# Transposing the last keys of the first attention as full 128x128 blocks, with the order of all engines drawn anew

## The edit

In `keys`, the second transpose of each group reads all 128 rows of the second tile of keys and uses the whole identity, so that it writes 128 columns in place of 32. The two groups of a bank now lie 256 columns apart, not 160, and fill the 512 columns of the bank. `key_stacks` reads the same first 160 columns of each group from the new place. There are 16 such transposes in the kernel, 4 for each batch. All tables of order are replaced as well, for all engines and all stages; the number of pieces stays.

```diff
@@ key_stacks (ScalarE)
-                src = bank[6 + h][:, 0:2 * KW].rearrange("p (g k) -> p g k", g=2)
+                src = bank[6 + h].rearrange("p (g k) -> p g k", g=2)[:, :, 0:KW]
@@ keys (TensorE)
-                dst = bank[6 + h][:, 0:2 * KW].rearrange("p (g k) -> p g k", g=2)
+                dst = bank[6 + h].rearrange("p (g k) -> p g k", g=2)
                 for gg in range(2):
                     g = 2 * h + gg
                     src = KN[:, :, HG * g:HG * g + HG, :].rearrange("p t h c -> p t (h c)").bitcast(F32)
                     nc.tensor.transpose(dst[:, gg, 0:P], src[:, 0, :], ident)
-                    last = nc.tensor.transpose(dst[:, gg, P:KW], src[0:TP, 1, :], ident[0:TP, 0:TP])
+
+                    last = nc.tensor.transpose(dst[:, gg, P:2 * P], src[:, 1, :], ident)
@@ the tables of order, one line each of many
 PLAN_SP = {
...
-    "second_weights": [[14389, 14395, 28061, 38108, 39646, 41268]],
-    "load_context1": [[14407], [24876], [31482], [35078]],
+    "second_weights": [[14303, 20351, 37782, 38711, 38717, 39963]],
+    "load_context1": [[16834], [26161], [26783], [33821]],
...
 PLAN_POOL = {
...
-    "norm_d": [[30641, 30668], [35461, 35489], [44684, 44712], [49438, 49465]],
+    "norm_d": [[29339, 29366], [36087, 36369], [42404, 42431], [50460, 50487]],
...
 PLAN_ACT = {
...
-    "split1": [[17564, 36848, 39570, 40496, 42911]],
+    "split1": [[27086, 35745, 38880, 39905, 41282]],
```

More of the change, by code:

```diff
@@ L107 @@
 PLAN_SP = {
-    "constants": [[6, 1272, 10975]],
-    "load_x": [[0], [1040], [2704], [5590]],
-    "load_context": [[1260], [4711], [7811]],
-    "second_weights": [[14389, 14395, 28061, 38108, 39646, 41268]],
-    "load_context1": [[14407], [24876], [31482], [35078]],
[L113 to L117, removed]
[4 rows of a table removed]
+    "constants": [[6, 1275, 11710]],
+    "load_x": [[0], [1040], [2650], [5017]],
+    "load_context": [[1263], [4630], [7684]],
+    "second_weights": [[14303, 20351, 37782, 38711, 38717, 39963]],
+    "load_context1": [[16834], [26161], [26783], [33821]],
+    "store": [[45500], [51580], [56071], [57948]],
+    "spread_first": [[13525, 13768, 14309, 14837, 15446, 16068, 16828, 17426, 18206], [19410, 19652, 19658, 20345,
+        21231, 22039, 23071, 23897, 24761], [25564, 25806, 26155, 27395, 28207, 29137, 30071, 30734, 31637], [32995,
+        33830, 33836, 34351, 35302, 35988, 36923, 37776, 38705]],
+    "spread_second": [[38891, 39939, 39951, 39969, 39981, 40711, 40883, 41182, 41571, 41709, 41891, 42185, 42658,
[4 rows of a table added]
 }
@@ L124 @@
     "constants": [[0, 15, 32, 60, 289, 340, 368]],
[L125 to L135, removed]
-    "norm_d": [[30641, 30668], [35461, 35489], [44684, 44712], [49438, 49465]],
+    "norm_a": [[710, 737], [1760, 1787], [4261, 4288], [7424, 7452]],
+    "values": [[1888], [5018], [8123], [10920]],
+    "key_tails": [[1925, 1983], [4202, 5058], [7556, 7933], [9897, 10858]],
+    "norm_b": [[7992, 8019], [12392, 12419], [14863, 14891], [23197, 23224]],
+    "stage_b": [[14995, 15446, 16068, 16828, 17426, 18206, 18759, 19316], [20952, 21231, 22039, 23071, 25420, 25555,
+        25691, 26155], [27468, 28207, 30319, 30455, 30734, 31637, 32372, 32857], [35163, 36108, 36243, 36923, 37776,
+        39217, 39587, 40188]],
+    "split1": [[35289, 35847, 39343, 40314, 41383]],
+    "stage_c": [[19754, 19781, 23667, 23694, 24817, 24844, 25290, 26778, 26806], [26574, 26601, 30187, 30215, 32016,
+        32044, 32986, 33735, 33762], [33477, 33504, 36514, 36542, 38576, 38603, 39088, 40056, 40084], [40648, 40675,
+        44303, 44330, 46232, 46259, 47136, 48438, 48465]],
+    "norm_d": [[29339, 29366], [36087, 36369], [42404, 42431], [50460, 50487]],
 }
@@ L139 @@
     "warm_up": [[0, 18]],
[L140 to L145, removed]
@@ L146 @@
-    "group": [[2322, 2429, 2478, 2543, 2593, 2665, 3001], [2890, 3055, 3107, 3259, 3311, 3383, 3634], [3683, 3797,
[6 rows of a table removed]
[L153 to L156, removed]
[9 rows of a table removed]
-    "stage_c": [[18671, 19695, 20323, 20406, 20426, 20692, 20870, 21031], [27096, 27118, 27139, 27160, 27470, 28555],
-        [33978, 34000, 34021, 34042, 34340, 35280], [40073, 40096, 41062, 41083, 41372, 42859]],
@@ L168 @@
[L168 to L173, removed]
@@ L174 @@
-    "prepare_d": [[34947, 36069, 37753], [40444, 41985, 44926], [46139, 46320, 49178], [51071, 51475, 53224]],
-    "stage_d": [[39657, 40145, 40329, 40587, 40829, 41013, 41283, 41510, 41715, 42159, 42628, 43056, 43209, 43500,
[4 rows of a table removed]
+    "split0": [[2787, 3389, 4104, 6258, 6505, 7200, 7919, 8735]],
+    "prepare_a": [[1174], [2836], [5654], [8634]],
+    "query_stacks": [[1706, 1990, 2247, 3660], [4302, 5071, 5963, 6403], [7399, 8042, 8686, 9414], [10076, 10976,
+        11194, 12224]],
+    "key_stacks": [[1465, 1500, 1534, 1569, 1607, 1756, 1791, 1826], [3947, 3982, 4069, 4153, 4822, 4857, 4892, 4927],
+        [6365, 7096, 7131, 7166, 7779, 7814, 7849, 7884], [9470, 9504, 9539, 9848, 10652, 10739, 10774, 10809]],
@@ new lines @@
+    "group": [[2308, 2422, 2471, 2536, 2585, 2658, 2979], [2885, 3028, 3080, 3183, 3236, 3339, 3562], [3611, 3725,
[6 rows of a table added]
+    "output": [[5365], [8319], [11142], [14016]],
+    "prepare_b": [[11534, 12374, 13462], [14894, 18278, 19347], [22317, 23867, 25500], [28553, 30193, 32932]],
+    "base": [[14521], [20889], [27405], [35099]],
+    "gelus": [[13773, 13959, 14070, 14139, 14461, 14573, 14834, 14946, 15288, 15443, 15512, 15756, 15824, 16065, 16174,
[9 rows of a table added]
+    "stage_c": [[16122, 17325, 19890, 19913, 19934, 20187, 20362, 20451], [27063, 27176, 27196, 27217, 27454, 28724],
+        [33821, 33843, 33864, 33953, 34266, 34355], [40553, 40782, 41006, 41369, 41589, 43147]],
@@ new lines @@
+    "exps_c": [[20719, 21002, 21571, 21759], [27685, 27854, 28776, 28965], [34527, 34788, 35458, 35646], [42031, 42200,
+        42582, 42870]],
+    "moves_c": [[21547, 21825, 22050, 22462], [28602, 28694, 29279, 29421], [35076, 35712, 35832, 35963], [42767,
+        43117, 43336, 43480]],
+    "cross": [[22989, 23311, 23480, 23519, 23558, 24010, 25372], [29840, 30336, 30375, 30415, 30454, 31536, 32829],
+        [36778, 37381, 37550, 37589, 37628, 38056, 39213], [44050, 44405, 44573, 44612, 44652, 45607, 47407]],
@@ L180 @@
+    "prepare_d": [[35406, 36380, 38828], [41089, 42247, 45144], [45794, 46427, 49399], [51545, 51992, 53404]],
+    "stage_d": [[39992, 40319, 40503, 40733, 40956, 41230, 41641, 41816, 41979, 42400, 42938, 43232, 43431, 43819,
[4 rows of a table added]
 }
 PLAN_DVE = {
-    "constants": [[0, 1037, 1125, 1138, 1211, 1256, 1264, 1272, 16849, 16862]],
-    "normalised": [[581, 672, 844, 863, 882, 906, 925, 976], [1689, 1779, 2102, 2215, 2235, 2357, 2376, 2504], [3660,
-        3750, 3923, 4016, 4088, 4267, 4995, 5527], [7331, 7422, 7594, 7681, 7700, 7812, 8123, 8180]],
@@ L185 @@
[L185 to L190, removed]
-        ],
@@ L192 @@
-    "biased": [[720], [2632], [3485], [6714]],
-    "split0": [[4393, 5060, 5120, 5180, 6053, 9119, 9485, 10904]],
-    "maxima": [[1834, 1873, 1927, 1965, 2026, 2064, 2119, 2158, 2208, 2227], [2248, 2319, 2427, 2466, 2555, 2594, 2692,
[9 rows of a table removed]
-    "normalise": [[3224, 3246], [3776, 3799], [4540, 4563], [5240, 5267], [6191, 6392], [7010, 7032], [7688, 7716],
-        [8254, 8276], [9331, 9353], [9985, 10007], [10742, 10764], [11178, 11200], [12121, 12166], [12748, 12770],
-        [13274, 13321], [13946, 13968]],
@@ L207 @@
-    "output": [[5659], [8646], [11540], [14317]],
-    "norm_b": [[5871, 5961, 7940, 8417, 9799, 10819, 10963, 11676], [13048, 13138, 13311, 13340, 13359, 13384, 13988,
-        14377], [16980, 18121, 20232, 20251, 20270, 20295, 21389, 21440], [24867, 24958, 26346, 26671, 27250, 27659,
-        27685, 27891]],
-    "halves_b": [[13165, 13390], [17168, 18147], [22787, 23754], [30632, 30679]],
-    "routing": [[12153, 12372, 12412, 12422, 12564, 12657, 13015, 13035], [16896, 16918, 16958, 16968, 17137, 17159,
-        17203, 17223], [24553, 24591, 24631, 24641, 25393, 25468, 25490, 25684], [30104, 30126, 30166, 30667, 30741,
-        31086, 31910, 31931]],
@@ L215 @@
-    "stage_b": [[14873, 15495, 16027, 16786, 17439, 18061, 18786, 19270, 19569], [20070, 21330, 22072, 23191, 23820,
-        24798, 25408, 25965, 26286], [27053, 27983, 28872, 30044, 30757, 31404, 32318, 32801, 33088], [33887, 35000,
-        35703, 36900, 37990, 38463, 39198, 39956, 40273]],
-    "norm_c": [[19641, 19732, 19996, 20014, 20033, 20058, 20130, 20181], [26358, 26448, 26621, 26639, 26658, 26683,
-        26702, 26803], [33160, 33250, 33423, 33442, 33551, 33575, 33779, 33830], [40402, 40493, 40665, 40684, 40703,
-        40759, 40841, 40892]],
@@ L221 @@
-    "maxima_c": [[20977, 21009, 21040, 21053, 21084, 21130, 21492, 21523, 21582, 21594, 21626, 21698], [27583, 27615,
```

(131 more changed lines are left out.)

## What the kernel has to compute

```python
def _L0_xattn_ref(q, k, v, attention_mask, Wq, bq, Wk, bk, Wv, bv, Wo, bo):
    ...
    qm = _split_heads(q @ Wq.T + bq)
    km = _split_heads(k @ Wk.T + bk)
    vm = _split_heads(v @ Wv.T + bv)
    scores = jnp.einsum('bnlh,bnph->bnlp', qm, km) / np.sqrt(HEAD_DIM).astype(np.float32)
    mask = attention_mask[:, None, None, :]
    scores = jnp.where(mask, scores, MASK_FILL)
    attn = jax.nn.softmax(scores, axis=-1)
    out = jnp.einsum('bnlp,bnph->bnlh', attn, vm)
    ...
x = x + _L0_xattn_ref(_layernorm(x, axis=-1), ctx_1024, ctx_1024, mask_BxS2_bf1, ...)
x = x + _L0_ffn_ref(_layernorm(x, axis=-1), ...)      # 8 experts, top 2
x = x + _L1_xattn_ref(_layernorm(x, axis=-1), ctx_1024, ...)
x = x + _L1_ffn_ref(_layernorm(x, axis=-1), ...)      # 32 experts, top 6, and a shared one
```

## The kernel as it stood

| | before |
|---|---|
| median of 3 runs | 597.2 us (596.64 to 597.66) |
| the profiled execution | 596.67 us, span 594.9 us |
| TensorE busy with matmuls | 569.7 us, 96% of the span, 2,512 instructions |
| TensorE weight loads | 374.7 us, 63% |
| VectorE | 401.7 us, 68% |
| ScalarE | 322.5 us, 54% |
| GpSimd | 105.4 us, 18% |
| mean granted TensorE clock | 0.997 |

### One profiled run, no edit

The page is one execution under the profiler, slowest core; times in us unless marked ns, Lnnn a source line. Parts: engine busy times, 40 slices in busy tenths (PEclk is TensorE's granted clock), DMA queues, the critical chain, the costliest instruction groups (busy, mean ns, idle before and its releaser), DMA issues.

```text
span 594.9 us, 8098 instructions
## 1 busy us (share of the span) xinstructions
PE 569.7 (96%) x2512; PEld 374.7 (63%) x2512; DVE 401.7 (68%) x1265; ACT 322.5 (54%) x566; POOL 105.4 (18%) x120
## 2 busy tenths in 40 slices
PE   4899999999999999999999899999899999999997
PEld 3556666665566667656676466666666676666664
DVE  6888989774132344666637585777889999768564
ACT  1587688766454476644855348745292542342321
POOL 3111110000111311242202432126201110100000
PEclk9999999999999999999999999999899999999999
DMA  4400000300311100101111011061321233341431
GB/s 119 195 15 10 18 10 2 105 39 19 107 36 35 54 20 19 36 28 54 60 31 44 14 42 44 1 199 39 122 75 51 90 119 98 111 138 62 143 120 56
DMA packets 23306, 38.35 MB, mean 64 GB/s; under 512 B 3776, under 2 KB 9536, under 8 KB 22880
## 3 DMA queue, kind: packets, MB, share of 16 engines
q1 hardware_dynamic: 22832, 37.44, 19.9%
q10 hardware_dynamic: 432, 0.40, 0.2%
HBM read 36.45 MB, written 1.38 MB: 64 GB/s over the span
## 4 chain that ended last, share of the span: by engine, by line
PE 80%; DVE 10%; ACT 4%; issue 2%; POOL 2%; DMA 1%; DVEq 0%; POOLq 0%; ACTq 0%
PE ps L1681 16%; PE ps L1493 9%; PE ps L1495 9%; PE ps L1851 9%; PE ps L1494 9%; PE ps L1488 3%; PE ps L1568 3%; PE ps L1588 3%; PE ps L1500 3%; PE ps L1603 2%; PE ps L1600 2%; PE ps L1758 1%; PE ps L1738 1%; DVE NM L1156 1%; PE ps L1530 1%
## 5 line engine op out<-in xcount | busy, mean ns | idle before, releaser
L1493 PE MATMUL ps<-xThi,w1s 128*128 128x512 f32 x256 | 147.5, 576 | 2.9 <-DVE h L1445 2.6
L911 ACT ACTIVATE h<-ps,early 128x512 f32<-128x512 f32 x128 | 86.7, 687 | 88.8 <-PE ps L1495 68.9
L1681 PE MATMUL ps<-h,w2s 128*128 128x512 f32 x256 | 122.5, 594 | 3.3 <-DVE ty L1245 3.2
L1495 PE MATMUL ps<-xTlo,w1s 128*128 128x512 f32 x256 | 101.4, 396 | 0.0
L1494 PE MATMUL ps<-xThi,w1s 128*128 128x512 f32 x256 | 100.9, 394 | 0.0
L1002 ACT ACTIVATE s<-ps 128x512 f32<-128x512 f32 x68 | 40.7, 598 | 95.4 <-PE ps L1495 93.8
L1493 PEld LDWEIGHTS ps<-xThi,w1s 128*128 128x128 f32 x256 | 48.5, 190 | 37.3 <-issue 18.2
L1681 PEld LDWEIGHTS ps<-h,w2s 128*128 128x128 f32 x256 | 46.2, 189 | 35.5 <-issue 23.8
L1494 PEld LDWEIGHTS ps<-xThi,w1s 128*128 128x128 f32 x256 | 48.7, 190 | 28.6 <-issue 24.3
L776 POOL TENSOR_TENSOR acc_o<-acc_o,ty 128x512 f32<-128x512 f32 x32 | 41.9, 1310 | 140.2 <-DVE ty L1245 115.7
L1445 DVE TENSOR_TENSOR h<-s,ps 128x512 f32<-128x512 f32 x68 | 46.5, 684 | 28.2 <-PE ps L1495 21.0
(11 more groups left out here) (264 smaller groups left out, 889.6 us busy)
## 6 DMA issues: line engine op xcount, KB each, us to landing
CB<-ct_rows SPq DMA_DIRECT2D x128, 128.0 KB, 2.9
WB<-wt_rows SPq DMA_DIRECT2D x32, 256.0 KB, 3.2
w2s<-w_dram SPq DMA_DIRECT2D x2, 2048.0 KB, 8.5
raw<-gu_dram SPq DMA_DIRECT2D x4, 512.0 KB, 3.8
x_in<-x_dram SPq DMA_DIRECT2D x4, 256.0 KB, 2.9
w2s<-dn_dram SPq DMA_DIRECT2D x1, 1024.0 KB, 5.7
out_dram<-ty SPq DMA_DIRECT2D x4, 256.0 KB, 2.9
late<-late_dram SPq DMA_DIRECT2D x1, 608.5 KB, 7.5
```

Of the source, the lines that this page charges most:

```text
L911: nc.scalar.activation(h32[:, c % HR, :], bank[c % 2], ACT.Gelu, bias=b1T[:, c:c + 1]).then_inc(b_gelu.sem, 1)
L1493: M(dst, w[0], xThi[:, x, :], start=start, stop=False)
L1495: return M(dst, w[0], xTlo[:, x, :], start=False, stop=stop)
L1681: M(bank[2], w2s[:, c * P:(c + 1) * P], h32[:, c % HR, :], start=(c % 4 == 0), stop=(c % 4 == 3)).then_inc(b_y.sem, 1)
```

## Measured

The edit hardly moved the run time (-0.42%).

| | before | after |
|---|---|---|
| median of 18 runs | 596.97 us (595.67 to 598.34) | 594.68 us (592.75 to 596.05) |
| ratio | | 0.9958, 95% interval 0.9947 to 0.9969 |
| span of the profiled execution | 594.9 us | 592.9 us |

The kernel is faster by 0.42%, 2.5 us.

A forecast was written before the change was run, and what follows sets the result against it. The prediction took TensorE, busy for 96% of the span, to bound the kernel. From 597.2 us it took 2.7 us for the transposes, added 0.3 us for waits and 0.6 us for the order: 595.4 us, range 592.6 to 599.6 us.

The forecast's parts named there:

- the 32-row shape holds its weight load back: Key transposes, first attention: the change of shape delays the 32-row one's weight load, idle for 0.18 us; this goes away.
- a full transpose is not dearer: Key transposes, first attention: four full ones take 0.44 us of TensorE's stream, against 0.81 us for full and 32-row in turn.
- ScalarE's copies cost the same: First attention: ScalarE's copies read the same 160 columns per group as before, at unchanged cost.
- The term of 0.37 us saved in each half: First attention after the first batch: 0.37 us less for each of six halves of the keys, 2.2 us.
- The term for the first batch, 0.5 us: First batch, where ScalarE waits 3.27 us for these transposes: their end comes some 0.5 us earlier, an estimate.
- 0.3 us for waits: Of the 2.7 us saved by the transposes, 0.3 us was allowed to go to waits for other engines.
- there is less to win than to lose: New order, all stages: known TensorE waits after the attention are small (3.2 us for VectorE), so 0.6 us was added.
- strongest way to the other side: Later stages: two and a half more 2.1 us waits, 5.3 us, less 2.4 us saved, give 600.1 us; slower had 0.25.

## Review

### Why the prediction was right, and where its terms were not

The prediction was 595.4 us from 597.2 us, with 55% for faster. Measured was a ratio of 0.9958 (0.9947 to 0.9969), 594.68 us. The direction held, and the size came near, 2.5 us less where 1.8 us less was forecast. But one of its steps, the loss that the order of the rest was to bring, did not come, and a part of the gain from the shape was put too high.

**The main cause: the steps between 128 and 32 rows of the array.** A half of the keys is the four transposes that fill one bank; a corner is one of the transposes with 32 rows and 32 columns of before, a full one has 128 of both. The prediction said that the 32-row shape holds its weight load back and that a full transpose is not dearer. This held, and so did its step that ScalarE's copies cost the same: 426 ns each on average, before and with the shape changed alone. Before, the transposes of the keys alternated between the two shapes, and each step cost 0.17 to 0.26 us from start to start, the half 0.81 us to the next matmul; with four full ones the starts lie 0.11 us apart. When the same four were only put in the sequence full, full, corner, corner, the corner behind a corner cost 0.06 us and only the steps between the shapes stayed at 0.18 and 0.20 us; six halves took 3.56 us in place of 4.86 us. When the corner was made of all 128 rows with the same 32 columns, no load of the four waited, and the six halves again took 3.56 us (the kernel's time, 0.9992 with an interval of 0.9973 to 1.0012, could not confirm that). So the number of rows makes the gap, and not the number of columns. With the shape changed alone the kernel took 0.9972 of the time before (0.9953 to 0.9991), 1.7 us less, two thirds of the whole by the central values and between 0.5 and 2.8 us by the interval.

The Trainium skill, TensorEngine Tiling (Array Packing), section Key Properties, says: "Mode switching requires drain: Changing tiling mode (not just tile) drains the TensorE". The traces agree: before the first corner behind two full transposes the loads stood idle for 0.17 us, and before none of four full ones in a row. That the gap is such a drain is an inference from this; the runs show the step between row counts as its condition, not what the engine does in it.

**The term of 0.37 us saved in each half was too high.** The prediction let four full transposes take 0.44 us of TensorE's time in place of 0.81 us. The transposes alone are even shorter, 0.35 us where nothing is waited for. But in the kernel with the shape changed alone, up to 0.71 us pass to the next matmul. In one half a wait of 0.19 us for ScalarE's copy of the queries, hidden before, comes to light. In the two longest (0.71 and 0.66 us) the load of the next product stands idle for 0.32 and 0.28 us without a cause that the trace names, and this stays open. The mean saving was 0.27 us for each of the six, 1.6 us and not 2.2 us. The term for the first batch, 0.5 us, was the right size for the transposes themselves (2.60 us to 2.07 us), but only 0.25 us of it reached TensorE's next matmuls, which wait for ScalarE's copies there. Together that is 1.9 us, where the prediction had 2.4 us, already less 0.3 us for waits. In the profiled execution 1.5 us of it were left at the end of the first attention.

**The step that failed: "there is less to win than to lose" in the order, 0.6 us lost.** The new tables alone measured 0.9987 (0.9972 to 1.0002): perhaps nothing, more likely a gain of some 0.8 us, and a loss of 0.6 us (1.001) lies outside the interval. The prediction counted 3.2 us of waits that the order could win. In all, TensorE's waits for other engines from 140 us to the end add up to 8.5 us before. Its strongest way to the other side, further waits of 2.1 us each in the later stages, did not come: the longest there is 1.8 us. By its own sum it gave 600.1 us, beyond the range of up to 599.6 us. The sum hides two large terms, and the prediction named neither with its size.

- A loss at the start. VectorE takes up its work in the order of its table. The conversion of the first mask, and behind it 1.0 us of filling arrays, stand ahead of the statistics of x, and the mask lands at 6.3 us where x was there at 4.0 us in before. So VectorE stands still, and TensorE's first transposes of x move from 9.1 to 12.7 us. With these two turned back within the new order, TensorE started at 9.5 us and the kernel took 0.9919 of the time before in place of 0.9958: 2.3 us given away (1.1 to 3.5 us, an estimate from the two intervals). That the mask's conversion stood first could have been read from the tables ahead of the result.
- A gain behind the first attention. In the table, "corners together" is the kernel before with the two full transposes of a half ahead of its two corners, "all rows, 32 columns" the one with corners made of all 128 rows, "two products earlier" the one in which VectorE takes up two of its products with the routing weights earlier, "new order, statistics first" the changed kernel with the start of VectorE turned back, and "order alone" has the new tables with the corners of before. The table has the stretch from the start of the last product with the last keys to the end, in one profiled execution each. "Clock" is what the record of granted clock takes away in that stretch, as 5 us times (1 - granted), summed over the slices of 5 us below full clock, without the last one or two, in which TensorE worked for under 1 us. "Left" is the stretch less that, an estimate that a slice at 0.66 does 0.66 of its work.

| kernel | from, us | to, us | stretch | clock | left |
|---|---|---|---|---|---|
| before | 140.4 | 594.9 | 454.5 | 1.7 | 452.8 |
| shape alone | 139.3 | 593.8 | 454.5 | 1.7 | 452.8 |
| corners together | 139.1 | 592.0 | 452.9 | 0.1 | 452.8 |
| all rows, 32 columns | 139.9 | 596.2 | 456.3 | 3.4 | 452.9 |
| two products earlier | 140.5 | 597.5 | 457.0 | 3.4 | 453.6 |
| after | 141.2 | 592.9 | 451.7 | 1.7 | 450.0 |
| new order, statistics first | 139.4 | 591.3 | 451.9 | 1.7 | 450.2 |
| order alone | 144.5 | 595.0 | 450.5 | 0.0 | 450.5 |

The four kernels with the old tables unchanged agree to 0.1 us once the clock is taken out, and the three with the new ones to 0.5 us. The new order is 2.3 to 2.8 us shorter there. The waits of TensorE for other engines, summed from 140 us to the end, go the same way: 8.2 to 8.5 us in those four, 5.7 to 6.1 us in the three with the new order, and 9.1 us in the one with two products earlier, whose stretch is 0.8 us longer. So the gain has the size of the waits that are gone. Most of them are those for VectorE's products with the routing weights (3.2 us to 0.2 us); a new one of 0.9 us for another result of VectorE takes some back. Which entries of the new tables remove them is not shown: when the old order was changed in VectorE's two places alone, the waits turned into waits for a layer norm (3.7 us) and the kernel was slower, 1.0016 (1.0001 to 1.0031).

**The rows of the clock** are a part of why small changes scatter here, and not all of it. These are the slices of 5 us well below full clock in before, first, and then in after, by start and end, TensorE's busy time and granted clock:

```profile
420.00:425.00 5.00, 3.65 (x11) 0.66 0.07 26
```

```profile
20.00:25.00 5.00, 4.24 (x16) 0.67 0.97 398
425.00:430.00 5.00, 3.59 (x11) 0.66 0.31 105
```

A mean of 0.66 is a mix of the two levels, 1.2 and 2.4 GHz. One such dip takes up to 5 x 0.34 = 1.7 us, as much as the change of shape gives. The one at 420 us (425 us in after) comes behind a wait of TensorE for VectorE, of 1.7 us before and 1.8 us after. The early one, within 15 to 30 us, was in the profiles of all kernels with a new order or other transposes, and not in those of before and of the one with two products earlier; what brings it stayed open. It lies in a part with waits and need not cost what it takes away: with the shape changed alone, the slices from 15 to 25 us had a granted clock of 0.84 and 0.82, 1.7 us by the same reckoning, and yet from the end of TensorE's first four transposes of queries to its next transposes of keys it took 16.8 us (16.75 to 33.57 us), as before at full clock (17.12 to 33.87 us).

Nor does the mean granted clock of an execution order the times. Of 26 executions of the kernel before in one job, those recorded at 0.997 took 596.4 to 596.9 us, those at 0.987 to 0.989 took 597.5 to 598.2 us, and those at 0.994, in between, 599.6 to 599.8 us. The times of one kernel fall into such groups, 3 to 5 us from end to end, and a median of a dozen depends on how many fall into each. So differences of under 2 us are told here by their intervals and by the traces, not by the medians.

In sum, by the central values: 1.7 us by the shape and 0.8 us by the order (the start giving back about as much as the later stages won) make the 2.5 us measured. The predicted terms, 2.4 us and minus 0.6 us, came near it partly by luck, as their errors, 0.7 us too much and 1.4 us too little, partly cancelled.

### What to carry to other kernels

Where a matmul uses fewer rows of the array than its neighbours, compare the distances between the starts of TensorE's matmuls: here both steps were paid, 0.20 us down and 0.18 us up against 0.11 us between full ones. Filling the tile to 128 rows takes both away, and putting the small ones next to each other halves their number. An idle "issue" stretch before a load is a hint alone: such idle of 0.24 us also stands before loads of full transposes behind products of 512 columns (at 113.5 us before), while the product ahead was still under way. When all tables of order are replaced at once, read the first 10 us by themselves: what each engine does first, against when its data lands, cost some 2.3 us here and could be undone by two numbers. A wait that ends on one item of an in-order engine is not a saving until the next item on that engine, here a layer norm, has been followed too.

### What the runs showed of the hardware that was not expected

A corner transpose (32 rows, 32 columns) directly behind another starts 0.06 us later, a full one behind a full one 0.11 us later: alone, the small shape is the faster one. The loss is at the step to the small shape (0.20 us) and back (0.18 us). A product with 32 columns but all 128 rows shows no such step.

In the first batch the same full transposes, in the shape-changed kernel with the old order, start 0.21 us apart at 13 us, and in the changed kernel 0.11 us apart at 16.5 us, with a granted clock of 1.00 recorded in both places (12 to 14 us and 16 to 18 us). The pace of TensorE's starts at the beginning of the execution was not told by that record.
